# A weight's load and turning moved from the setup into the first step, and gathers spread more evenly

### What does this kernel compute?

```python
def _cin_layer(X0, Xi, W, b):
    H = W.shape[0]                                   # 128
    F0_, Fi = (X0.shape[1], Xi.shape[1])             # 39; 39, 128, 128
    Wr = W.reshape(H, F0_, Fi)
    return jnp.einsum('hjk,bjd,bkd->bhd', Wr, X0, Xi) + b[None, :, None]

e = jnp.stack([tbl_0[ids[:, 0]], ..., tbl_38[ids[:, 38]]], axis=1)   # 1024 x 39 x 16
X0 = Xi = e
for W, b in Ws:                                      # (W0, b0), (W1, b1), (W2, b2)
    Xi = _cin_layer(X0, Xi, W, b)
    res.append(Xi.sum(axis=2))
z = jnp.concatenate(res, axis=1)
h = jnp.concatenate([z, dense_ctx], axis=1)
h = jnp.maximum(h @ W_top1 + b_top1, 0.0)
h = jnp.maximum(h @ W_top2 + b_top2, 0.0)
y = h @ W_top3
```

### What does the change do?

`GATHERS`, the number of gathers that Pool issues in each of the 16 slices, has at most four in a slice. Pool makes the identity before it waits for the ids; clearing part of `e_both` goes to VectorE, which makes its constants ahead of W0. W1 is loaded in five pieces, and its turning begins with two groups ahead of V. W2's load is issued at the end of step -1's loads, and its ten groups are turned in slices 10 to 15 of step 0 through the two `side` banks, evacuated by ScalarE three groups later.

```diff
-    GATHERS = (4, 3, 2, 2, 0, 2, 6, 2, 2, 2, 2, 2, 2, 2, 5, 1)
+    GATHERS = (3, 3, 2, 2, 0, 2, 4, 2, 3, 2, 3, 2, 3, 2, 4, 2)
+    W1_PIECE, W1_FIRST = 2, 2
+    W2_AT = ((10, 6), (11, 1), (11, 6), (12, 1), (12, 6), (13, 1), (13, 6), (14, 1), (14, 6), (15, 1))
+    W2_OUT_AT = [(d, g + 3) for d, g in W2_AT]
...
-            sp.dma_start(w12_raw, W1).then_inc(w1_in, 16)
+            for i, loaded in enumerate(w1_in):
+                a, b = i * W1_PIECE * BANK, min((i + 1) * W1_PIECE * BANK, FIELDS * H)
+                sp.dma_start(w12_raw[:, a:b], W1[:, a:b]).then_inc(loaded, 16)
...
-            sp.wait_ge(setup_ps, SETUP - SETUP_W2)
-            sp.dma_start(w12_raw, W2).then_inc(w2_in, 16)
...
                     rep(c + 1, 1)
                     pair_tile(c + 1, PAIR_TILES)
+                    if not layer1:
+                        after(sp, setup_ps, SETUP)
+                        sp.dma_start(w12_raw, W2).then_inc(w2_in, 16)
...
-            pool.wait_ge(ids_in, 16)
-            nc.gpsimd.tensor_copy(idx[:, :], ids_sb[:, 0, :]).then_inc(idx_ready, 1)
             nc.gpsimd.memset(ident[:, :], 0.0).then_inc(zeroed, 1)
...
-            nc.gpsimd.memset(e_both[:, WRAPPED:WRAPPED + FIELDS, :], 0.0).then_inc(e_cleared, 1)
+            pool.wait_ge(ids_in, 16)
+            nc.gpsimd.tensor_copy(idx[:, :], ids_sb[:, 0, :]).then_inc(idx_ready, 1)
...
+                    if following and layer1 and not previous and (d, g) in W2_OUT_AT:
+                        q = W2_OUT_AT.index((d, g))
+                        n = piece_width(q)
+                        act.wait_ge(w2_ps, q + 1)
+                        nc.scalar.activation(w2_t[:, BANK * q:BANK * q + n], side[:, q % 2, 0:n],
+                                             ACT.Copy).then_inc(w2_ready, 1)
...
+            nc.vector.memset(e_both[:, WRAPPED:WRAPPED + FIELDS, :], 0.0).then_inc(e_cleared, 1)
...
+                    if following and layer1 and not previous and (d, g) in W2_AT:
+                        q = W2_AT.index((d, g))
+                        if q == 0:
+                            pe.wait_ge(w2_in, 16)
+                            after(pe, x0t_ready, 4 * (c + 2))
+                        after(pe, w2_ready, q - 1)
+                        for i, j in enumerate(range(GROUP * q, min(GROUP * (q + 1), FIELDS))):
+                            last = nc.tensor.transpose(side[:, q % 2, i * H:(i + 1) * H],
+                                                       w12_raw[:, j * H:(j + 1) * H], ident[:, :])
+                        last.then_inc(w2_ps, 1)
```

More of the change, by code:

```diff
@@ L211, in build_tower @@
         x2_dram = nc.dram_tensor("x2_scratch", [D, P, H], f32, kind="Internal").ap()
-        w0_in, w1_in, w2_in, ids_in, dense_in, small_in, top_in = (
-            sem(n) for n in ("w0_in", "w1_in", "w2_in", "ids_in", "dense_in", "small_in", "top_in"))
+        w0_in, w2_in, ids_in, dense_in, small_in, top_in = (
+            sem(n) for n in ("w0_in", "w2_in", "ids_in", "dense_in", "small_in", "top_in"))
+        w1_in = [sem(f"w1_in{i}") for i in range(-(-GROUPS // W1_PIECE))]
         consts_made, zeroed, own_made, e_cleared = (
@@ L222, in build_tower @@
         setup_ps, setup_hi, setup_lo = sem("setup_ps"), sem("setup_hi"), sem("setup_lo")
+        w2_ps, w2_ready = sem("w2_ps"), sem("w2_ready")
         idx_ready, gathered, e_mid_ready, e_cur_ready = (
@@ L286, in halves, with w1_batch, v_batch, piece_width @@
             return [(1, c)] * layer1 + [(0, c + 1)] * following
-        SETUP_W1, SETUP_W2 = GROUPS, GROUPS
+        SETUP_W1 = GROUPS
         SETUP_V = -(-PAIR_TILES // 4)
-        SETUP = SETUP_V + SETUP_W1 + SETUP_W2
+        SETUP = SETUP_V + SETUP_W1
+        def w1_batch(q):
+            return q if q < W1_FIRST else SETUP_V + q
+        def v_batch(q):
+            return W1_FIRST + q
+        def piece_width(q):
+            return min(BANK, FIELDS * H - BANK * q)
         @block.sync
@@ L495, in _, with w1_upper @@
         def _(act):
-            def setup_copy(batch, dst, rows, width):
+            def w1_upper(q):
+                batch = w1_batch(q)
+                n = piece_width(q)
                 act.wait_ge(setup_ps, batch + 1)
-                nc.scalar.activation(dst, ring[0:rows, batch % RING, 0:width], ACT.Copy).then_inc(setup_hi, 1)
-            batch = 0
+                nc.scalar.activation(w1_hi[:, BANK * q:BANK * q + n], ring[:, batch % RING, 0:n],
+                                     ACT.Copy).then_inc(setup_hi, 1)
+            for q in range(W1_FIRST):
+                w1_upper(q)
             for q in range(SETUP_V):
+                batch = v_batch(q)
                 act.wait_ge(setup_ps, batch + 1)
@@ L508, in _ @@
                 last.then_inc(setup_hi, 1)
[L509 to L514, removed]
+            for q in range(W1_FIRST, GROUPS):
+                w1_upper(q)
             def step(c, odd, layer1, following, previous, mlp, gathers):
@@ L647, in _ @@
         def _(dve):
+            nc.vector.memset(e_both[:, WRAPPED:WRAPPED + FIELDS, :], 0.0).then_inc(e_cleared, 1)
+            nc.vector.memset(dense_t[:, :], 0.0).then_inc(dense_cleared, 1)
+            nc.vector.memset(wtop1[:, 3, :], 0.0).then_inc(dense_cleared, 1)
+            dve.wait_ge(consts_made, 1)
+            nc.vector.tensor_reduce(own[:, :], ident[:, :].rearrange("p (d b) -> p b d", d=D), AX.X,
+                                    ALU.add).then_inc(own_made, 1)
+            dve.wait_ge(own_made, 1)
+            for i in range(BLOCK_SLOTS):
+                last = nc.vector.tensor_copy(blocks[:, i, FIELDS, :], own[:, :])
+            last.then_inc(own_made, 2)
             dve.wait_ge(w0_in, 16)
@@ L662, in _, with w1_lower @@
             last.then_inc(v_made, 1)
[L663 to L687, removed]
+            def w1_lower(q):
+                batch = w1_batch(q)
+                n = piece_width(q)
                 dve.wait_ge(setup_hi, batch + 1)
@@ L691, in _ @@
                                         ALU.subtract).then_inc(setup_lo, 1)
+            for q in range(W1_FIRST):
+                w1_lower(q)
+            for t in range(PAIR_TILES):
+                rows = ROWS_OF[t]
+                batch = v_batch(t // 4)
+                if t % 4 == 0:
+                    dve.wait_ge(setup_hi, batch + 1)
+                last = nc.vector.tensor_tensor(v_lo[0:rows, t, :],
+                                               ring[0:rows, batch % RING, t % 4 * H:(t % 4 + 1) * H],
+                                               v_hi[0:rows, t, :].bitcast(f32), ALU.subtract)
+                if t % 4 == 3 or t == PAIR_TILES - 1:
+                    last.then_inc(setup_lo, 1)
+            for q in range(W1_FIRST, GROUPS):
+                w1_lower(q)
+            dve.wait_ge(small_in, 48)
+            nc.vector.tensor_scalar(b0_sum[:, :], b0_col[:, :], float(D), None, ALU.mult).then_inc(bias_sums, 1)
+            nc.vector.tensor_scalar(b2_sum[:, :], b2_col[:, :], float(D), None, ALU.mult).then_inc(bias_sums, 1)
+            dve.wait_ge(top_in, 96)
             dve.wait_ge(bias_ps, 1)
@@ L809, in _, with w1_turned @@
             pe.wait_ge(consts_made, 1)
-            batch = 0
             def bank_free(batch):
-                after(pe, setup_hi, batch - RING + 1)
-                after(pe, setup_lo, min(batch - RING + 1, SETUP_V + SETUP_W1))
+                after(pe, setup_lo, batch - RING + 1)
+            def w1_turned(q):
+                batch = w1_batch(q)
+                bank_free(batch)
+                if q % W1_PIECE == 0:
+                    pe.wait_ge(w1_in[q // W1_PIECE], 16)
+                for i, j in enumerate(range(GROUP * q, min(GROUP * (q + 1), FIELDS))):
+                    last = nc.tensor.transpose(ring[:, batch % RING, i * H:(i + 1) * H],
+                                               w12_raw[:, j * H:(j + 1) * H], ident[:, :])
+                last.then_inc(setup_ps, 1)
+            for q in range(W1_FIRST):
+                w1_turned(q)
             pe.wait_ge(v_made, 1)
             for q in range(SETUP_V):
+                batch = v_batch(q)
                 bank_free(batch)
@@ L870, in side_work @@
                             after(pe, g_ready, G_GROUPS * c)
+                            pe.wait_ge(w2_ready, GROUPS)
                         last = nc.tensor.matmul(side[:, 0, 0:P], w2_t[:, j * H:(j + 1) * H], g_t[:, j, :],
@@ L968, in _ @@
             pe.wait_ge(setup_hi, SETUP)
-            pe.wait_ge(setup_lo, SETUP_V + SETUP_W1)
+            pe.wait_ge(setup_lo, SETUP)
             steps(pe, step)
```

### Where does the old version spend its time?

One profiled execution on the slowest core, in us unless ns is written; L12 is line 12 of the kernel. 1 busy time (PEld: TensorE's weight loads), 2 busy tenths in 40 slices (PEclk: granted clock), 3 DMA queues, 4 the chain that ended last, 5 costly groups with the idle time before them and its releaser, 6 DMA issues.

```text
span 1372.0 us, 23243 instructions
## 1 busy us (share of the span) xinstructions
PE 1272.0 (93%) x6037; PEld 1042.9 (76%) x6037; DVE 1077.9 (79%) x2674; ACT 1041.5 (76%) x3356; POOL 898.0 (65%) x671
## 2 busy tenths in 40 slices
PE   3269999999999999999999999999999999999976
PEld 2247777788878888788878788788878888888855
DVE  3058999878887878888888888878898888889950
ACT  2228988788788878888778878888778878788742
POOL 6667777887678766877668776787768454460001
PEclk8559999999999999999999999999999999999988
DMA  6243222422233222421224222322124222220010
GB/s 223 41 117 70 62 67 72 101 68 51 60 86 68 60 53 72 94 73 42 61 66 94 53 67 72 91 56 60 48 70 101 51 60 75 80 43 8 18 39 0
DMA packets 71116, 92.39 MB, mean 67 GB/s; under 512 B 31776, under 2 KB 53792, under 8 KB 69696
## 3 DMA queue, kind: packets, MB, share of 16 engines
q1 hardware_dynamic: 60836, 87.75, 24.7%
q0 software_dynamic: 9984, 2.58, 2.2%
q10 hardware_dynamic: 156, 0.48, 0.2%
HBM read 21.03 MB, written 10.95 MB: 23 GB/s over the span
## 4 chain that ended last, share of the span: by engine, by line
PE 84%; DVE 6%; issue 3%; POOL 3%; ACT 2%; DMA 1%; ACTq 0%; DVEq 0%; POOLq 0%
PE ring L960 19%; PE ring L962 19%; PE ring L961 19%; PE side L937 5%; PE side L871 5%; PE l_ps L858 4%; PE l_ps L860 4%; PE l_ps L859 4%; POOL e_in L410 3%; DVE x_s L749 3%; DVE terms L794 2%; PE side L890 2%; PE side L921 1%; PE side L899 1%; ACT terms L634 1%
## 5 line engine op out<-in xcount | busy, mean ns | idle before, releaser
L634 ACT ACTIVATE terms<-ring,e_both 128x128 f32<-128x128 f32 x2944 | 839.4, 401 | 212.8 <-PE ring L962 207.5
L960 PE MATMUL ring<-w_hi,x_hi 128*128 128x512 f32 (+1 forms) x1280 | 555.4, 434 | 8.3 <-DVE terms L794 4.6
L794 DVE SCALAR_TENSOR_TENSOR terms<-ring,e_both,terms 128x128 f32<-128x128 f32 x1792 | 507.4, 342 | 57.2 <-PE ring L962 55.1
L962 PE MATMUL ring<-w_hi,x_lo 128*128 128x512 f32 (+1 forms) x1280 | 499.2, 390 | 0.0
L961 PE MATMUL ring<-w_lo,x_hi 128*128 128x512 f32 (+1 forms) x1280 | 497.2, 388 | 0.0
L749 DVE TENSOR_REDUCE x_s<-terms 128x32 f32<-128x800 f32 x512 | 488.6, 975 | 0.8 <-ACT terms L634 0.7
L453 POOL TENSOR_TENSOR pairs_lo<-pairs,pairs_hi 117x1024 fp32r<-117x1024 f32 (+1 forms) x104 | 250.2, 2405 | 228.0 <-ACT pairs_hi L551 227.8
L410 POOL DMA_INDIRECT e_in<-in_tbl,idx x312 | 305.7, 980 | 84.5 <-issue 75.1
L960 PEld LDWEIGHTS ring<-w_hi,x_hi 128*128 128x128 f32 x1280 | 242.8, 190 | 64.4 <-DVE terms L794 13.9
L962 PEld LDWEIGHTS ring<-w_hi,x_lo 128*128 128x128 f32 x1280 | 241.1, 188 | 50.5
L961 PEld LDWEIGHTS ring<-w_lo,x_hi 128*128 128x128 f32 x1280 | 243.5, 190 | 40.0
(11 more groups left out here) (68 smaller groups left out, 616.3 us busy)
## 6 DMA issues: line engine op xcount, KB each, us to landing
pairs<-x_t SPq DMA_DIRECT2D x312, 156.0 KB
x_scratch<-x_s SPq DMA_DIRECT2D x32, 256.0 KB, 2.2
x_r<-x_scratch SPq DMA_DIRECT2D x8, 1024.0 KB, 5.9
x_rep<-x_t SPq DMA_DIRECT2D x45, 156.0 KB
g_t<-in_L_rec_W SPq DMA_DIRECT2D x2, 2496.0 KB, 11.1
e_in<-in_tbl,idx POOLq DMA_INDIRECT x312
x_scratch<-e_both SPq DMA_DIRECT2D x8, 312.0 KB, 8.4
xb<-x_scratch SPq DMA_DIRECT2D x8, 312.0 KB
```

Source lines behind the costliest of these rows:

```text
L634: last = nc.scalar.activation(term(d, ACT_BEFORE[d][g] + i), twos(ring[:, (GROUPS * d + g) % RING, i * H:(i + 1) * H]), ACT.Copy, scale=sc ...
L794: nc.vector.scalar_tensor_tensor(out=acc, in0=y, scalar=scale_of(j, d), in1=acc, op0=ALU.mult, op1=ALU.add).then_inc(dve_unit, 1)
L960: nc.tensor.matmul(acc, x1_hi[:, x], w1_hi[:, w], start=True, stop=False)
L962: nc.tensor.matmul(acc, x1_lo[:, x], w1_hi[:, w], start=False, stop=True).then_inc(y_group, 1)
```

### What were the times without the change?

| what | value |
|---|---|
| time, median of 3 runs (lowest to highest) | 1373.75 us (1372.15 to 1375.64) |
| the profiled execution: its own time; its span | 1375.43 us; 1372.0 us |
| busy: PE, DVE, ACT, POOL | 1272.0, 1077.9, 1041.5, 898.0 us |
| chain that ended last: PE, DVE, issue, POOL, ACT, DMA | 84, 6, 3, 3, 2, 1% |
| 40 to 60 us: PE busy; POOL busy | 3.00 us; 12.91 us |
| 97 to 257 us (step 0 nearly): PE, DVE, ACT, POOL busy | 152.18, 143.65, 132.33, 120.10 us |
| 257 to 415 us: PE, DVE, ACT, POOL busy | 155.86, 133.63, 131.01, 117.61 us |
| granted PE clock, 60 to 80 us; 100 to 120; 120 to 140 | 0.54; 0.85; 1.00 |

### Did it help?

Run time went up by 0.72%.

The changed kernel takes 1384.05 us (median of ten runs, 1382.32 to 1388.23) against 1374.24 us for the kernel before: a ratio of 1.0072, 95% interval 1.0058 to 1.0085, some 9.8 us slower. Its profiled execution took 1385.76 us, with a span of 1383.8 us.

What follows compares the result with a forecast made beforehand. Pool's 39 gathers set the pace up to about 52 us; from about 100 us TensorE is close to its limit. Sum -1.2 - 0.5 + 9.5 + 2 = +9.8 us, taken as 1383 us, range 1375 to 1390 us.

Steps and rivals of the forecast that it cites:

- W2's load ahead of pair tile 8: SyncE's queue, first step: tile 8 about 11 us later, about 1 us of slack; +9.5 us in the sum.
- Order or sharing: At tile 8: W2's load shares the engines, its turns fit TensorE's gaps, 1371 us; chance of faster 0.11.
- The turns of W2: First step, VectorE taking turns as the limit: 39 turns, 0.45 us for four, about 4.4 us, counted as 2 us.
- The small gains: Ahead of the first gather, about 1.2 us given back; evening out the gathers, 0.5 us in the sum.
- The steady steps: Pool is not on the chain there, so evening out the gathers gives about 0 to 1 us.

### Why was the prediction right?

The forecast was 1383 us, from a sum of 9.8 us of loss; the ten runs gave 9.8 us, and the two profiled executions 10.8 us by the beginning of step 1 (the first full step is step 0). The starts of one copy that ScalarE makes once in each step, in its second slice, serve as a clock. By the copies of steps 0 and 1 the sum is -2.54 + 10.2 + 3.1 = +10.8 us, where the forecast had -1.7 + 9.5 + 2. The mechanism was right; that the totals agree to a tenth is partly luck, as the terms were off by 0.8, 0.7 and 1.1 us and the first offsets part of the others.

- **The main cause: W2's load ahead of pair tile 8.** Tile 8 is the first tile of pair products that Pool multiplies in step 0. The prediction said that the 2.5 MB load of W2 would hold up this tile's loads in SyncE's queue by about 11 us, that ScalarE would wait for the tile in order, and that 9.5 us would be lost. With the load alone put back into the setup the kernel took 1375.72 us instead of 1384.05 us, the copies of steps 0 and 1 came 10.2 us earlier, and tile 8 was multiplied at 103.73 instead of 114.48 us. The chain was the one foretold: in the changed kernel ScalarE waited 8.9 us in front of the tile's upper part, and TensorE stood for 7.86 us behind a full ring. W2 landed at 113.05 us there, and the last of tile 8's transfers 1.3 us behind it. The delay of the tile was forecast well, 11 us against 10.75 us; the loss was 0.7 us larger than forecast because only 0.55 us of the delay were absorbed, where the 9.5 us had allowed 1.5 us.
- **Order or sharing.** The prediction allowed that W2 might share the engines with the tile and so cost little. With W2 issued right behind tile 8's loads on the same queue, tile 8 came at 103.95 us and the time was 1377.62 us, so the order decides which tile pays; Pool then waited 2.33 us for tile 9. With W2 on ScalarE's queue instead, issued at 90.81 us and so ahead of tile 7's loads too, the time was 1384.03 us: a second queue did not separate the transfers. The last transfer of tile 7 took 10.33 us there, against 4.58 us with W2's load and turning in the setup, and VectorE waited 6.7 us for the tile, against 1.5 us in the changed kernel. The Trainium skill says in DMA: Bandwidth & Descriptors, Issuing engines are not separate DMA queues, that transfers issued by different engines run on the same 16 DMA engines and interleave; the trace of that run agrees, by tile 7's 10.33 us. The Trainium skill says in DMA: Bandwidth & Descriptors, Queues, rings and completion order, that a DMA engine consumes one ring's descriptors in order; the trace of the changed kernel agrees, by tile 8's 13.99 us behind W2.
- **The turns of W2.** Predicted 2 us: 39 transposes at 0.45 us for four, 4.4 us, less what fits into a step where VectorE takes turns as the limit. Measured 3.1 us: with load and turning both back in the setup the time was 1372.37 us, and the 3.1 us between the two copies were gone. With only the load put back, the chain from 185 to 230.8 us runs through TensorE alone, and eight of the ten groups of turns lie on it at 0.44 us each; only the last two fall where VectorE is the limit. So more of the turns than assumed met TensorE at its limit. They had cost nothing in the setup, where the gathers set the pace: in the kernel before PE was busy for 3.00 of the 20 us from 40 to 60 us.
- **The small gains were undersized.** Predicted 1.7 us, 1.2 us from an earlier start of the gathers and 0.5 us from their even spread; measured 2.5 us (load put back) to 2.9 us (load and turning put back). The gathers start 1.14 us earlier, as forecast. But in the first step of the kernel before, the chain runs through the last three of the four gathers between tile 8's multiply and its lower part, and one of the four (1.25 us) is gone. With the load in the setup the lower part begins at 109.79 us, 112.79 us before: 1.65 us of it is tile 8's earlier multiply, 1.35 us the shorter way from there to the lower part. Not all of the 3.00 us reaches the copy, which came 2.54 us earlier, as the chain then runs through TensorE and no longer through Pool. The constants, the spread and W1's five pieces were not run apart, so the share of each is not shown.
- **The steady steps.** Forecast: the even spread brings about nothing there. From VectorE's partial sum of z0 (one in each step) in step 1 to the last one, 246.97 to 1181.16 us before and 257.72 to 1192.12 us after, the time is 934.2 and 934.4 us.

The last 0.9 us of the 11.8 us between the two profiled spans arise behind the last of those sums; they were not followed.

### What carries over to other kernels?

Before moving a load out of a setup that is hidden behind something else, look whose transfers stand behind it at the new place: the delay is charged to the next consumer without slack, here 10.2 of 10.75 us, and issuing it from another queue did not remove it, since the engines are shared. Work that was hidden in a gather-bound setup cost nothing there; in a step whose chain runs through TensorE, 4.4 us of transposes cost 3.1 us. And a wait can hide small gains: measure them with the wait gone.

### What did the runs show of the hardware that was not expected?

TensorE's pause of 7.86 us at the beginning of step 0 also cost clock. Ahead of it a 512-column matmul started every 0.23 us (the 2.4 GHz level); after it six gaps in a row were 0.43 us (the 1.2 GHz level), before 0.23 us returned. The granted clock of the stretch from 120 to 140 us was 0.94, where the kernel before had 1.00. Here it was hidden, since TensorE could go on only at 122.92 us, when tile 8's lower part was done. TensorE's timeline in the changed kernel:

```profile
119.60 0.63 PE L1013 MATMUL ring<-w_lo,x_hi 128*128 128x512 f32 x1
120.03 0.63 PE L1014 MATMUL ring<-w_hi,x_lo 128*128 128x512 f32 x1
120.45 0.63 PE L1012 MATMUL ring<-w_hi,x_hi 128*128 128x512 f32 x1
...
123.72 0.40 PE L1012 MATMUL ring<-w_hi,x_hi 128*128 128x512 f32 x1
123.95 0.40 PE L1013 MATMUL ring<-w_lo,x_hi 128*128 128x512 f32 x1
```

The starts of consecutive rows (119.60, 120.03, 120.45; then 123.72, 123.95) show the two levels; the second column, which is modelled, overlaps.
